# A two-block sequence layer on one core: table load, variances, setup work and gather lists moved

## The chip, the cores and the metric

The kernel runs on one core of a Trainium2 chip. The metric is device time in microseconds (us), from the start of the program to its end on that core; lower is better. Time before: 1360.0 us, the median of 3 runs (1358.4 to 1367.74).

## The reference

The input is x, 2048 tokens of 512 values, all float32. Two blocks follow, each added to x and normalized over its 512 values:

```python
x = L0_attn_x
x = _layernorm(x + _L0_attn_ref(x, ...), axis=-1)
x = _layernorm(x + _L0_ffn_ref(x, codebook, idx_gate, idx_up, idx_down), axis=-1)
```

The first block projects x to h (64 values a token), runs four layers and projects back:

```python
def body(h, p):
    y = silu(layernorm(h, l1w, l1b))
    y = sconv(y, pr + 1j * pi, lr + 1j * li)   # a complex decaying recurrence over the tokens
    h = h + y * scl
    y = layernorm(h, l2w, l2b)
    y = silu(einsum('bld,fd->blf', y, w1) + b1_)
    return (h + einsum('blf,df->bld', y, w2) + b2_, None)
```

The second block is a gated one, 512 to 1376 to 512, whose three weight matrices are looked up: each index names one of 8192 rows of 8 values of a codebook. `h = silu(x Wg) * (x Wu)`, and the output is `h Wd`.

## The kernel before

Every engine has its own program, written out by hand; semaphores (`wait_ge`, `then_inc`) order them. An engine works through its program in order, so an instruction that waits holds up all that is behind it on that engine. PE multiplies matrices, DVE is VectorE, ACT is ScalarE, POOL is GpSimd (here it only issues gathers), SP issues most DMAs.

**Looking up the gate and up weights.** The 1376 rows make 11 tiles of 128 (the last of 96). For each tile the indices are split into a low part (0 to 511) and a high part (0 to 15). `turn_parts` on PE transposes both, `keep_parts` on ACT copies the result to `parts_t` (three buffers), `parts_out` on SP writes them to memory, and `spread_parts` on SP reads one quad (four index columns) back, broadcast to all partitions, into `bc` (five buffers). SP's program writes parts 1 to 7, then broadcasts quad 7, then writes parts 8 to 10, then broadcasts quad 8 and on. For a quad, DVE compares `bc` with four columns of row numbers (`one_hots`, four instructions into one of two buffers), PE multiplies the codebook with these one-hots in eight products (`candidates`), and DVE keeps the candidate whose high part fits (`choose`). After four quads PE adds up a group (`add_up`), ACT copies it to the weights (`keep_picked`), DVE keeps the rounding rest (`keep_rest`). Quads 0 to 8 are handled in setup, two more in each slot, the other 284 in the gated part.

**Gathers.** The down weights, and a few groups of the gate weights (`POOLED`), come by indirect DMAs on POOL, 16 a block. The first 192 and one gate group's 16 are chained: within 16 gathers, POOL waits at three places (`BURSTS`) until the earlier ones have landed. The others are spread over the quads of the gated part by a table (`gathers_at`, read by `in_step`): so many gathers when a quad's candidates are done, from the eleventh quad of that part on (`FIRST_STEP`). A block of down weights is needed at `turn_down`, early in its tile.

**Setup (0 to about 90 us).** DVE's program builds angle tables by doubling (`double(0)` to `double(8)`; each squares a complex number and renormalizes it with `unit`), with `one_hots` and `choose` between the doublings, then layer matrices (`mix`, `turn`), whose end is `layer_made`. PE transposes x and projects it to h between the quads.

**Slots (about 90 to 280 us).** The four layers times four chunks of 512 tokens are 16 slots t. Several stages of different slots overlap in one slot: ACT's program is `square2(t-1)`, `root1(t)`, `root2(t-2)`, silu, `keep_picked`, `silus(t-2)`, `square1(t+1)`. DVE's is state copy, `add_mixed(t-1)`, `one_hots`, `xn` (it needs `root1`), `norm2`, `choose`, `add_back(t-3)` (it needs `ff_back` of PE), product, scan, product, `one_hots`, `choose`.
**Then** 16 tiles of projection back and normalization (about 280 to 340 us), the gated part (340 to 1290), whose tiles are gone through in pairs (down products run in the odd tile of a pair), and the last tile with the output.

## Time and profile before

| what | before |
|---|---|
| median of 3 runs | 1360.0 us (1358.4 to 1367.74) |
| the profiled execution | 1359.67 us |
| its span | 1357.9 us |
| PE busy | 1258.3 us (93%) |
| DVE busy | 1053.8 us (78%) |
| ACT busy | 272.3 us (20%) |
| POOL busy | 843.2 us (62%) |
| chain that ended last | PE 79%, DVE 9%, issue 6%, ACT 3% |

The span runs from the first to the last instruction; the execution's own time has 1.8 us more around it. A share of busy time is a mean over stages with different limits, so the stretches are read one by one below. In a row of the timeline, the bracket at the end says how long the engine was idle before it and which engine's work ended that.

### The profile page before, as it was taken

How to read it: one execution, taken by the hardware profiler on the slowest of the kernel's cores; microseconds unless marked ns; L12 is line 12 of the kernel's file. 1: busy time of each engine (PE TensorE's matmuls, PEld its weight loads, DVE VectorE, ACT ScalarE, POOL GpSimd, SP SyncE). 2: the span in 40 equal slices, each digit the busy share in tenths (PEclk: the TensorE clock that was granted, in tenths of full speed). 3: DMA queues.
4: the chain of work that ended last, by engine and by line, in shares of the span. 5: the costliest groups of instructions: out<-in, count | busy, mean ns of one | idle time of the engine just before them, and what ended most of it. 6: DMA issues, size and time to landing. Idle time of an engine off the chain costs nothing.

```text
span 1357.9 us, 20711 instructions
## 1 busy us (share of the span) xinstructions
PE 1258.3 (93%) x7362; PEld 925.9 (68%) x7362; DVE 1053.8 (78%) x2356; ACT 272.3 (20%) x461; POOL 843.2 (62%) x815
## 2 busy tenths in 40 slices
PE   6868899878999999999999999999999999989988
PEld 4544444435777777777776777777777777778766
DVE  3898788868898777888777888778888678877636
ACT  2316566566000000001000001000001000000015
POOL 3666666666477666776666766666776566667600
PEclk8969999999999999999999999999999999999989
DMA  9122222210344323333223433223444223433203
GB/s 229 26 70 55 44 44 50 47 19 6 91 98 89 74 64 75 89 89 89 67 68 77 89 89 88 65 66 81 89 89 87 59 66 88 88 70 69 43 1 124
DMA packets 94619, 98.79 MB, mean 73 GB/s; under 512 B 48109, under 2 KB 52981, under 8 KB 94518
## 3 DMA queue, kind: packets, MB, share of 16 engines
q1 hardware_dynamic: 64884, 89.16, 21.9%
q0 software_dynamic: 25600, 3.33, 8.3%
q10 hardware_dynamic: 4034, 4.98, 1.2%
q8 instruction: 60, 0.98, 0.3%
q14 instruction: 41, 0.34, 0.1%
HBM read 92.50 MB, written 4.90 MB: 72 GB/s over the span
## 4 chain that ended last, share of the span: by engine, by line
PE 79%; DVE 9%; issue 6%; ACT 3%; another core or an unknown queue 1%; ACTq 1%; DVEq 0%
PE cand L666 41%; PE bank L666 37%; DVE one_hot L1052 3%; DVE work L1036 2%; DVE chosen L1070 1%; DVE work L1300 1%; ACT L439 1%; PE cand L838 1%; DVE h L1262 0%; ACT work L439 0%; DVE h L1036 0%; ACT x L519 0%; PE bank L927 0%; DVE small L1036 0%
## 5 line engine op out<-in xcount | busy, mean ns | idle before, releaser
L408 POOL DMA_INDIRECT stage_down<-in_L_ffn_codebook,idx_down x688 | 721.2, 1048 | 385.0 <-issue 179.5
L666 PE MATMUL cand<-one_hot,book 128*128 128x512 f32 (+1 forms) x2592 | 662.2, 397 | 20.1 <-issue 10.6
L1052 DVE TENSOR_SCALAR one_hot<-bc,low_of 128x512 fp32r<-128x512 uint16 (+1 forms) x1296 | 541.9, 480 | 102.6 <-PE cand L666 54.5
L666 PEld LDWEIGHTS cand<-one_hot,book 128*128 128x128 f32 x2592 | 484.8, 190 | 154.0 <-issue 37.1
L666 PE MATMUL bank<-x1t_hi,w 128*128 128x512 f32 (+1 forms) x704 | 249.4, 408 | 5.7 <-DVE w L1036 4.1
L1070 DVE SCALAR_TENSOR_TENSOR chosen<-bc,high_of,cand 128x512 f32<-128x512 uint16 (+1 forms) x324 | 235.3, 726 | 21.0 <-remote 9.8
L666 PEld LDWEIGHTS bank<-x1t_hi,w 128*128 128x128 f32 (+1 forms) x704 | 130.5, 187 | 45.1 <-issue 11.6
L395 POOL DMA_INDIRECT stage_gate<-in_L_ffn_codebook,idx_gate x112 | 120.0, 1071 | 63.8 <-issue 31.3
L666 PE MATMUL bank<-x1t_lo,w 128*128 128x512 f32 (+1 forms) x352 | 142.6, 405 | 0.7 <-issue 0.6
L472 ACT ACTIVATE w<-bank 128x128 fp32r<-128x128 f32 (+1 forms) x88 | 24.1, 274 | 478.9 <-PE bank L666 331.3
L666 PE MATMUL bank<-chosen,adder 128*32 128x128 f32 (+1 forms) x2592 | 92.5, 274 | 10.7 <-issue 10.6
L1036 DVE TENSOR_TENSOR x<-x,bank 128x512 f32<-128x512 f32 x84 | 57.2, 681 | 57.3 <-PE bank L666 38.0
L666 PEld LDWEIGHTS bank<-chosen,adder 128*32 128x32 f32 x2592 | 66.8, 110 | 41.4 <-issue 32.5
L666 PE MATMUL bank<-wd,act_hi 128*128 128x512 f32 x272 | 86.6, 398 | 1.8 <-issue 0.8
L666 PEld LDWEIGHTS bank<-x1t_lo,w 128*128 128x128 f32 (+1 forms) x352 | 65.8, 187 | 22.3 <-issue 8.3
L610 ACT ACTIVATE prod<-bank 128x512 f32<-128x512 f32 (+1 forms) x44 | 26.3, 598 | 256.5 <-PE bank L666 187.5
L666 PEld LDWEIGHTS bank<-wd,act_hi 128*128 128x128 f32 x272 | 50.0, 188 | 17.5 <-issue 5.4
L617 ACT ACTIVATE act_hi<-prod 128x512 fp32r<-128x512 f32 x40 | 25.2, 631 | 168.2 <-DVE prod L1036 119.8
L666 PE MATMUL bank<-wd,act_lo 128*128 128x512 f32 x136 | 53.8, 395 | 2.4 <-issue 2.4
L666 PE MATMUL bank<-work,mean_p 128*128 128x512 f32 x72 | 41.0, 670 | 10.4 <-issue 9.6
L1036 DVE TENSOR_TENSOR prod<-prod,bank 128x512 f32<-128x512 f32 (+1 forms) x44 | 29.9, 680 | 25.0 <-PE bank L666 25.0
L666 PEld LDWEIGHTS bank<-work,mean_p 128*128 128x128 f32 x72 | 14.3, 215 | 32.0 <-issue 29.7
(176 smaller groups left out, 777.7 us busy)
## 6 DMA issues: line engine op xcount, KB each, us to landing
bc<-index_parts SPq DMA_DIRECT2D x292, 256.0 KB
stage_down<-in_L_ffn_codebook,idx_down POOLq DMA_INDIRECT x688
bc<-index_parts_rest SPq DMA_DIRECT2D x32, 192.0 KB
x<-in_L_attn_x ACTq DMA_DIRECT2D x4, 1024.0 KB, 9.1
out_x<-x SPq DMA_DIRECT2D x16, 256.0 KB, 2.0
stage_gate<-in_L_ffn_codebook,idx_gate POOLq DMA_INDIRECT x112
index_parts<-parts_t SPq DMA_DIRECT2D x20, 32.0 KB
w_in<-in_L_attn_W ACTq DMA_DIRECT2D x2, 256.0 KB
```

Source lines behind the costliest of these rows:

```text
L395: pool.indirect_dma_start(stage_gate[:, j * CS:(j + 1) * CS], None, a["L0_ffn_codebook"], bass.IndirectOffsetOnAxis(ap=idx_gate[:, n, j:j ...
L408: pool.indirect_dma_start(stage_down[k % RING][:, q, j * CS:(j + 1) * CS], None, a["L0_ffn_codebook"], bass.IndirectOffsetOnAxis(ap=idx_do ...
L439: return act.activation(dst, src, ACT.Abs_reciprocal_sqrt, bias=eps[0:dst.shape[0], :])
L472: act.activation(w[group % WRING][:, 0, 0:nw], bank[3 + group % 2][:, 0:nw], ACT.Copy).then_inc(s["picked_hi"], 1)
L610: act.activation(prod[0:n, c % 2, :], bank[0][0:n, :], ACT.Silu).then_inc(s["gate_silu"], 1)
L617: act.activation(act_of(k)[0][0:n, c * C:(c + 1) * C], prod[0:n, c % 2, :], ACT.Copy).then_inc(s["act_hi_made"], 1)
L666: return pe.matmul(dst, lhs, rhs, start=start, stop=stop)
L838: done = pe.transpose(turned_x1[tile % 3][:, k * P:(k + 1) * P], x[:, tile, k * P:(k + 1) * P], ident[:, :])
L1036: return v.tensor_tensor(o, x0, x1, op)
L1052: done = v.tensor_scalar(one_hot[quad % 2][:, q, 0:nw], bc[quad % BCS][:, 0:nw], low_of[:, q:q + 1], None, ALU.is_equal)
L1070: v.scalar_tensor_tensor(chosen[quad % CHOSEN][:, 0:nw], bc[quad % BCS][:, nw:2 * nw], high_of[:, 0:1], cand[cand_of(quad)][:, 0:nw], ALU. ...
L1300: v.tensor_tensor_scan(g, cols[:, l, DECAY:DECAY + 1].to_broadcast([P, C]), u, begin, ALU.mult, ALU.add).then_inc(s["scanned"], 1)
```

## The change

- `preload_act_table` puts the table load of Abs_reciprocal_sqrt behind `square1(t+1)`, at the end of a slot of ACT.
- The two variances take one half of the partitions each (`mean_p[0:D]`, `mean_p[D:P]`) with 1/64 in place of 1/128.
- In setup, ACT makes two of the four one-hots of quads 4 to 8 (`hots`: the distance with Abs, then Relu of one minus it), and the four `mix` matrices; `double` calls `unit` only for every third k.
- The chained gathers wait at two places of 16 instead of three (`BURSTS`), the steps begin at the tenth quad (`FIRST_STEP`), and in odd tiles, outside the down products, a quad that had one gather has two (`AT_PAIR`).

```diff
-    BURSTS = (0, 6, 11)
-    AT_QUAD, AT_SUMS = (1, 2, 2, 3), (3, 2, 3, 3)
-    FIRST_STEP = 11
+    BURSTS = (0, 8)
+    AT_QUAD, AT_PAIR, AT_SUMS = (1, 2, 2, 3), (2, 2, 2, 3), (3, 2, 3, 3)
+    FIRST_STEP = 10
     EARLY = 8
+
+    SHARED = range(4, EARLY + 1)
...
+            if quad in quads_of(k):
+                return AT_PAIR[quad % 4]
         return AT_QUAD[quad % 4]
...
+            def hots(quad):
+
+                place = one_hot[quad % 2]
+                before = 2 * (quad - SHARED[0])
+                act.wait_ge(s["hot_biases"], 2)
+                act.wait_ge(s[f"bc_in{quad % BCS}"], 16 * (quad // BCS + 1))
+                act.wait_ge(s["candidates"], quad - 1)
+                for n in range(2):
+                    act.activation(place[:, LT - 2 + n, :], bc[quad % BCS][:, 0:4 * P], ACT.Abs, bias=less_low[:, n:n + 1]
+                                   ).then_inc(s["distance_made"], 1)
+                for n in range(2):
+                    act.wait_ge(s["distance_made"], before + n + 1)
+                    act.activation(place[:, LT - 2 + n, :], place[:, LT - 2 + n, :].bitcast(F32), ACT.Relu, bias=one[:, 0:1], scale=-1.0
+                                   ).then_inc(s["act_hot_made"], 1)
+
...
+            for l in range(L):
+                done = act.activation(mix[:, l, :], centre[:, :], ACT.Copy, scale=cols[:, l, SC_LIN:SC_LIN + 1])
+            done.then_inc(s["mix_made"], 1)
             act.wait_ge(s["mag_made"], 1)
...
+            hots(4)
             act.wait_ge(s["eps_made"], 1)
             square1(0)
             for k in range(1, TILES):
                 keep_parts(k, bank[(k - 1) % 3])
                 if k == 5:
                     keep_picked(0)
+                if k in (2, 4, 8):
+                    hots({2: 5, 4: 6, 8: 7}[k])
+            hots(EARLY)
...
                 square1(t + 1)
+
+                act.preload_act_table(ACT.Abs_reciprocal_sqrt)
...
+                        if quad in SHARED and m == 0 and q >= LT - 2:
+                            pe.wait_ge(s["act_hot_made"], 2 * (quad - SHARED[0]) + q - (LT - 2) + 1)
...
+            pe.wait_ge(s["mix_made"], 1)
...
-                mm(bank[1][:, :], mean_p[:, :], sq1).then_inc(s["var1"], 1)
+                mm(bank[1][:, :], mean_p[0:D, :], sq1[0:D, :]).then_inc(s["var1"], 1)
...
-                mm(bank[2][:, :], mean_p[:, :], sq2[i % 2]).then_inc(s["var2"], 1)
+                mm(bank[2][:, :], mean_p[D:P, :], sq2[i % 2][D:P, :]).then_inc(s["var2"], 1)
...
-                for q in range(LT):
+                for q in range(LT - 2 if quad in SHARED else LT):
...
-            v.memset(mean_p[:, :], 1.0 / P).then_inc(s["means_made"], 1)
+            v.memset(mean_p[:, :], 1.0 / D).then_inc(s["means_made"], 1)
...
+
+                squared = (S[10], S[11]) if k % 3 == 2 else (cosp[:, :, k + 1], sinp[:, :, k + 1])
                 tt(S[0], cosp[:, :, k], cosp[:, :, k], ALU.mult)
                 tt(S[1], sinp[:, :, k], sinp[:, :, k], ALU.mult)
-                link(v.scalar_tensor_tensor(S[11], cosp[:, :, k], 2.0, sinp[:, :, k], ALU.mult, ALU.mult))
-                link(tt(S[10], S[0], S[1], ALU.subtract))
-                unit(k + 1, S[10], S[11])
+                link(v.scalar_tensor_tensor(squared[1], cosp[:, :, k], 2.0, sinp[:, :, k], ALU.mult, ALU.mult))
+                link(tt(squared[0], S[0], S[1], ALU.subtract))
+                if k % 3 == 2:
+                    unit(k + 1, S[10], S[11])
...
-                v.tensor_scalar(mix[:, l, :], centre[:, :], cols[:, l, SC_LIN:SC_LIN + 1], None, ALU.mult)
```

The order of instructions at three places. First ACT in an odd slot, before: from `square1` (L482) over `square2` (L531), the roots (L439) and the silu (L567) to the two silus (L553).

```order
L482 ACTIVATE work<-h 128x512 [waits var1,h_made]
L531 ACTIVATE work<-h 128x512 [waits var2,h_mid]
L439 ACT_TABLE_LOAD [waits normed1]
L439 ACTIVATE work<-bank,eps 128x512 [waits var1]
L439 ACTIVATE work<-bank,eps 128x512 [waits normed2,var2]
L567 ACT_TABLE_LOAD [waits scanned]
L567 ACTIVATE work<-work,cols 128x512 [waits normed1]
```

ACT at the same place now (the lines are L503, L559, L445, L595).

```order
L503 ACTIVATE work<-h 128x512 [waits var1,h_made]
L603 ACT_TABLE_LOAD
L559 ACTIVATE work<-h 128x512 [waits var2,h_mid]
L445 ACTIVATE work<-bank,eps 128x512 [waits normed1,var1]
L445 ACTIVATE work<-bank,eps 128x512 [waits normed2,var2]
L595 ACT_TABLE_LOAD [waits scanned]
L595 ACTIVATE work<-work,cols 128x512 [waits normed1]
```

The first load stands one place earlier, ahead of `square2`, and waits for nothing. Next, ACT in setup, before: the copies of parts 4 to 10 (L445, into `parts_t`), one weight copy (L472) among them, and the first root of slot 0.

```order
L445 ACTIVATE parts_t<-bank 128x256 [waits parts_out1,parts_turned]
L445 ACTIVATE parts_t<-bank 128x256 [waits parts_out2,parts_turned]
L472 ACTIVATE w<-bank 128x128 [waits summed]
L445 ACTIVATE parts_t<-bank 128x256 [waits parts_out0,parts_turned]
L445 ACTIVATE parts_t<-bank 128x256 [waits parts_out1,parts_turned]
L445 ACTIVATE parts_t<-bank 128x256 [waits parts_out2,parts_turned]
L445 ACTIVATE parts_t<-bank 128x256 [waits parts_out0,parts_turned]
L445 ACTIVATE parts_t<-bank 128x256 [waits parts_out1,parts_turned]
L439 ACT_TABLE_LOAD
L439 ACTIVATE work<-bank,eps 128x512 [waits var1]
```

The end of the same stretch of ACT now, from the copy of parts 7 on; L488 is Abs and L492 Relu, of quad 7 first and then of quad 8.

```order
L451 ACTIVATE parts_t<-bank 128x256 [waits parts_out1,parts_turned]
L451 ACTIVATE parts_t<-bank 128x256 [waits parts_out2,parts_turned]
L488 ACTIVATE one_hot<-bc,less_low 128x512 [waits candidates,bc_in2,hot_biases]
L488 ACTIVATE one_hot<-bc,less_low 128x512
L492 ACTIVATE one_hot<-one_hot,one 128x512 [waits distance_made] x2
L451 ACTIVATE parts_t<-bank 128x256 [waits parts_out0,parts_turned]
L451 ACTIVATE parts_t<-bank 128x256 [waits parts_out1,parts_turned]
L488 ACTIVATE one_hot<-bc,less_low 128x512 [waits candidates,bc_in3,hot_biases]
L488 ACTIVATE one_hot<-bc,less_low 128x512
L492 ACTIVATE one_hot<-one_hot,one 128x512 [waits distance_made] x2
L445 ACT_TABLE_LOAD
L445 ACTIVATE work<-bank,eps 128x512 [waits var1]
```

Between the copies, and between the last copy and the root, four instructions a quad are new (quads 5 and 6 likewise, behind parts 2 and 4). Third, POOL's first chained gathers, before.

```order
L408 DMA stage_down<-in_L_ffn_codebook,idx_down 128x8 [waits index_down_in]
L408 DMA stage_down<-in_L_ffn_codebook,idx_down 128x8 x5
L408 DMA stage_down<-in_L_ffn_codebook,idx_down 128x8 [waits down_in0]
L408 DMA stage_down<-in_L_ffn_codebook,idx_down 128x8 x4
L408 DMA stage_down<-in_L_ffn_codebook,idx_down 128x8 [waits down_in0]
L408 DMA stage_down<-in_L_ffn_codebook,idx_down 128x8 x4
L408 DMA stage_down<-in_L_ffn_codebook,idx_down 128x8 [waits down_in0]
```

And POOL's first chained gathers now.

```order
L414 DMA stage_down<-in_L_ffn_codebook,idx_down 128x8 [waits index_down_in]
L414 DMA stage_down<-in_L_ffn_codebook,idx_down 128x8 x7
L414 DMA stage_down<-in_L_ffn_codebook,idx_down 128x8 [waits down_in0]
L414 DMA stage_down<-in_L_ffn_codebook,idx_down 128x8 x7
L414 DMA stage_down<-in_L_ffn_codebook,idx_down 128x8 [waits down_in0]
```

A wait stands after every eighth gather instead of after the sixth, eleventh and sixteenth.

## Rows read from the trace of the kernel before

**Rows 1.** Busy time by stretches: stretch, length, busy us by engine, PE clock, DMA.

```profile
204.00:238.00 34.00, 31.44 (x157) 16.62 (x156) 28.56 (x53) 20.75 (x29) 22.44 (x21) 1.00 0.22 50
...
800.00:900.00 100.00, 99.26 (x616) 77.88 (x615) 77.34 (x164) 8.76 (x19) 64.22 (x62) 1.00 0.34 74
```

**Rows 2.** Timeline of DVE in setup: start, length, line, what, count; renormalization; a mix.

```profile
36.12 0.63 DVE L1036 TENSOR_TENSOR small<-small 128x4 f32<-128x4 f32 x4
...
37.30 0.17 DVE L1036 TENSOR_TENSOR work<-tab,cosp 128x8 f32<-128x8 f32 x1
...
86.09 0.29 DVE L1211 TENSOR_SCALAR mix<-centre,cols 128x128 f32<-128x128 f32 x1
```

**Rows 3.** Timeline from the index parts to slot 0.

```profile
66.83 0.66 ACT L445 ACTIVATE parts_t<-bank 128x256 uint16<-128x256 f32 x2 [6.37 <-remote]
...
79.16 0.73 DVE L1070 SCALAR_TENSOR_TENSOR chosen<-bc,high_of,cand 128x512 f32<-128x512 uint16 x1
79.29 3.78 PE L666 MATMUL cand<-one_hot,book 128*128 128x512 f32 x8 [3.73 <-DVE one_hot L1052]
...
83.94 1.17 SPq L298 DMA_DIRECT2D index_parts_rest<-parts_t  x2
...
85.21 32.03 SPq L292 DMA_DIRECT2D bc<-index_parts  x10
...
89.43 1.68 DVE L1052 TENSOR_SCALAR one_hot<-bc,low_of 128x512 fp32r<-128x512 uint16 x4
...
93.42 0.68 DVE L1036 TENSOR_TENSOR work<-h,work 128x512 f32<-128x512 f32 x1
...
95.77 0.74 DVE L1036 TENSOR_TENSOR work<-work,tab 128x512 f32<-128x512 f32 x1
```

**Rows 4.** The page's groups of instructions and of DMA issues (last: us to landing).

```profile
L472 ACT ACTIVATE w<-bank 128x128 fp32r<-128x128 f32 (+1 forms) x88 | 24.1, 274 | 478.9 <-PE bank L666 331.3
...
out_x<-x SPq DMA_DIRECT2D x16, 256.0 KB, 2.0
```

**Rows 5.** Timeline of an odd slot (t = 9).

```profile
196.77 0.14 DVE L1277 COPY state<-bank 128x1 f32<-128x1 f32 x1
...
197.02 1.10 PE L666 MATMUL bank<-work,mean_p 128*128 128x512 f32 x2 [0.40 <-issue]
...
197.55 2.42 PE L666 MATMUL cand<-one_hot,book 128*128 128x512 f32 x8
...
198.20 1.28 ACT L439 ACT_TABLE_LOAD   x1
...
199.81 1.88 PE L666 MATMUL bank<-work,w2t 128*128 128x512 f32 x4
...
200.21 0.74 DVE L1036 TENSOR_TENSOR work<-h,work 128x512 f32<-128x512 f32 x1 [1.10 <-issue]
...
202.40 0.74 DVE L1262 SCALAR_TENSOR_TENSOR h<-bank,cols,h 128x512 f32<-128x512 f32 x1
```

**Rows 6.** Groups of DVE in 122.5 to 278 us: busy, mean | idle before, releasers.

```profile
L1262 DVE SCALAR_TENSOR_TENSOR h<-bank,cols,h 128x512 f32<-128x512 f32 x13 | 9.7, 746 | 11.6 <-remote 6.4 <-PE bank L666 5.3
...
L1036 DVE TENSOR_TENSOR work<-h,work 128x512 f32<-128x512 f32 x13 | 9.1, 703 | 14.4 <-issue 7.8 <-ACT work L439 6.6
```

**Rows 7.** Groups of ACT in the same stretch.

```profile
L567 ACT ACTIVATE work<-work,cols 128x512 f32<-128x512 f32 x13 | 10.6, 813 | 0.2
L531 ACT ACTIVATE work<-h 128x512 f32<-128x512 f32 x13 | 8.2, 633 | 51.1 <-DVE h L1036 35.6 <-issue 15.5
```

**Rows 8.** Timeline of PE: two variances back to back; one spread.

```profile
132.41 1.88 PE L666 MATMUL bank<-work,mean_p 128*128 128x512 f32 x4
...
201.67 1.13 PE L666 MATMUL bank<-work,w1t 64*128 64x512 f32 x4
```

**Rows 9.** POOL: the chained gathers as a group (9 to 359 us); the first stepped one.

```profile
L408 POOL DMA_INDIRECT stage_down<-in_L_ffn_codebook,idx_down x192 | 200.1, 1042 | 127.6 <-DMA stage_down<-in_L_ffn_codebook,idx_down 73.8 <-issue 47.5 <-DMA idx_down<-in_L_ffn_idx_down 6.2
...
368.97 1.05 POOL L408 DMA_INDIRECT stage_down<-in_L_ffn_codebook,idx_down  x1 [10.33 <-PE cand L666]
```

More of the change, by code:

```diff
@@ L179, in build @@
         high_of = sb("high_of", [P, 1])
+        less_low = sb("less_low", [P, 2])
+        one = sb("one", [P, 1])
         one_hot = [sb(f"one_hot{b}", [P, LT, 4 * P], F32R) for b in range(2)]
@@ L263, in build @@
             parts_turned parts_kept parts_out0 parts_out1 parts_out2 turned_x x_kept turned_w w_kept rows_turned cols_made sums_made b1_made bout_sum bout_made
-            h_sum h_begun phase_sqrt phase_tanh q_made mag_made link layer_made book_made
+            h_sum h_begun phase_sqrt phase_tanh q_made mag_made link mix_made layer_made book_made
             sq1_made var1 rs1_made normed1 silu_made turned_back scanned damped rotated state_kept mixed h_mid
@@ L267, in build @@
             attn_out x_added stats_made aggregated rstd_made shift_made x1_made x1_turned x1_hi x1_lo
-            bc_in0 bc_in1 bc_in2 bc_in3 bc_in4 one_hot_made candidates chosen_made summed picked_hi picked_lo
+            bc_in0 bc_in1 bc_in2 bc_in3 bc_in4 hot_biases distance_made act_hot_made one_hot_made candidates chosen_made summed picked_hi picked_lo
             gate_in down_in0 down_in1 down_in2 turned_down w_hi w_lo gate_made up_made gate_silu product act_hi_made act_lo_made
@@ L1094, in _ @@
             v.scalar_tensor_tensor(centre[:, :], ident[:, :], -1.0 / D, perm[:, :], ALU.add, ALU.add).then_inc(s["centre_made"], 1)
+            v.memset(one[:, :], 1.0).then_inc(s["hot_biases"], 1)
+            v.tensor_scalar(less_low[:, :], iota_low[:, LT - 2:LT], -1.0, None, ALU.mult).then_inc(s["hot_biases"], 1)
             v.tensor_copy(low_of[:, :], iota_low[:, :])
```

## The prediction

> **What bounds the kernel now.** I read the busy time by stretches first, then the timeline of the two stretches that the change touches (setup, and the sixteen slots of the state-space layers), then the idle time by groups of instructions there, and last the places where the gathers wait. In a stretch of the gated part PE is busy for 99.26 of 100 us; in a stretch of the slots PE is at 31.44 of 34 and VectorE (DVE) at 28.56 [rows 1]. So the gated part (about 340 to 1290 us) is PE's, its matrix products stay, and the question is how much earlier it can begin. It begins where the slots and the sixteen tiles behind them end, and the slots begin where setup ends.
>
> In setup the first normalization of slot 0 (`xn`) starts at 93.42 us and the product behind it at 95.77 [rows 3]. In front of it stands DVE work (angle tables, one-hots, layer matrices, done at 89.43) and beside it a chain: index parts transposed on PE, copied on ScalarE (ACT), written by SP, and read back as the broadcast that the next one-hot compares. In a slot DVE waits twice: for the reciprocal root, 14.4 us over 13 slots, 1.1 in each; and for the product that `ff_back` signals, 11.6 us in all, mostly in slots with even t, where PE puts a group's sums (`add_up`) ahead of that product [rows 6]. The first wait is plain in an odd slot: the table load runs from 198.20 to 199.48, the root follows, and DVE, idle for 1.10 us, starts `xn` at 200.21 [rows 5].
>
> **The change, part by part.**
>
> *Table load behind `square1`.* The load of 1.28 us leaves the stretch between `square2` and `root1` and falls into ACT's idle time ahead of `square2`. The root could then start at 198.2 and, at the 0.73 from 199.48 to 200.21, release `xn` at 198.9; DVE is busy until 200.21 - 1.10 = 199.1 and starts it then [rows 5]. What is late next differs by slot.
> - t = 1, 2: no `ff_back` yet; the silu and its product move with the root. 1.1 each: 2.2 us.
> - Odd t from 3 on: PE ends the `ff_back` product at 199.81 + 1.88 = 201.69, and DVE reached its addition at 202.40 [rows 5]. Without the 1.10 DVE arrives at 201.3 and waits for PE until about 201.75: 0.65 saved. That holds for six slots (3, 5, 9, 11, 13, 15; in 7 PE is late already): 3.9 us.
> - Even t from 4 on: the addition already waits for PE [rows 6]. DVE arriving earlier saves nothing: 0.
>
> *Means over half the partitions.* Both halves of `h` hold the same values, so 64 rows and 1/64 give the same mean; `variance1` uses the lower rows, `variance2` the upper. The two products of one `spread`, each on its own half, take 1.13 us together; two full-height variances back to back take 1.88 [rows 8]. Where the two variances follow each other without a wait, the pair should cost 0.75 less. That is so only where no state copy stands between them (t = 4, 8, 12); in the others `variance2` waits for DVE's copy, as the idle 0.40 ahead of it at 197.02 shows [rows 5]. These three are even slots that wait for PE: 3 x 0.75 = 2.25 us. The slots together: 2.2 + 3.9 + 2.25 = 8.35 us. The Trainium skill, TensorEngine Tiling (Array Packing), Key Properties, speaks against this part: it states that a change of tiling mode drains TensorE. No row here shows a drain by itself, nor a lone half-height product; that is the third rival.
>
> *Lighter setup on DVE.* A skipped renormalization saves the stretch from 36.12 to 37.30 less one dependent step of about 0.2: 1.0 us [rows 2], six times. Two one-hots of four less in quads 4 to 8 save half of 1.68, 0.84 each [rows 3]; the four `mix` products 0.29 each at most, 0.2 start to start [rows 2]. Together 6 + 4.2 + 0.8 = 11 us of DVE. Little of it is on the path, because the work goes to ACT, whose queue holds the copies of the index parts.
>
> *What ACT gets.* One quad's share is two `Abs` and two `Relu` with a pointer each. No row shows them. Bounds: the square without a pointer, 0.633, and the silu with two, 0.813 [rows 7]; I take the middle, 0.72, less 0.07 overlap: 2.65 us a quad (2.3 to 3.0). The Trainium skill, ScalarE: Activation LUTs, What ACT_TABLE_LOAD costs, has 280 ns + 0.833 ns a column with one pointer, less 93 ns back to back, an estimate of 2.45 us a quad; by it the sum below would be 0.6 us better, and the two rows on either side agree with it. The four `mix` copies (0.274 each, as the copy of the same size [rows 4]) stand ahead of copies that feed PE; I count 0.5 us of them.
>
> Now the queues in order. The copy of parts 4 starts at 66.83 after a wait of 6.37 [rows 3]; I put it at 67.3. Behind it now comes a quad's share (2.65), then parts 5, at 70.7, and SP's writes of parts 5 to 7 at 1.17 a tile [rows 3]: the broadcast of quad 7, queued behind them on SP, leaves at about 74.3. Its landing has bounds of 2.0 us (the output's tiles of the same size [rows 4]) and 4.2 (85.21 to 89.43, where nothing waited [rows 3]); I take 2.5, nearer to the row of the same size: 76.8. One-hots of half length, then `chosen` of quad 6 at 77.7 against 79.16: 1.5 earlier. The layer matrices end at 89.43 - 1.5 - 0.8 = 87.1. On ACT the share of quad 7, waiting for the same broadcast, ends at 79.5, and parts 9 and 10 queue behind it; on PE the six products of quad 7 that wait for it take 2.8 at the slow pace of 3.78 for eight, and the transposes of parts 10 queue behind those. Parts 10 reach SP 0.87 later, as from 83.07 to 83.94 now [rows 3]: 83.2. Broadcast 8 leaves at 84.5 and lands at 87.0, the share of quad 8 is done at 89.65, the table load at 90.95, and 0.73 later `xn` of slot 0 starts, at 91.7 instead of 93.42; the product behind it, after the silu's load and the silu, at about 94 instead of 95.77. I count 1.5 us.
>
> *Gathers.* The 192 chained ones wait for 73.8 us [rows 9], in 35 places (three per 16, but the first), 2.1 each. Two bursts instead of three per 16 leave out 12: up to 25 us less. POOL was idle for 10.33 us before its first gather by steps at 368.97 [rows 9], and slots that end 10 us earlier with a first step one quad earlier ask for less than both together. So the cover holds and I cost it at nothing; without it the first steps would start some us late, with no reader before quad 129. The one more gather at some quads of odd tiles makes the lists end 8 quads sooner; by the lists each tile's last gather stays 16 or more quads ahead of its transpose. POOL's work is not on PE's path: 0.
>
> **The sum.** The profiled execution took 1359.67 us (span 1357.9 and 1.8 around it), 0.3 below the median of the three runs. 1359.67 - 8.35 - 1.5 = 1349.8: I predict **1350 us**.
>
> **Rivals.**
> *The slots belong to PE.* PE is busy for 31.44 of 34 us [rows 1]; if what looks like DVE's turn in odd slots is PE's modelled end, and the variances do not overlap, only t = 1, 2 gain: 1359.67 - 2.2 - 1.5 = 1356. Against it: in the odd slot DVE did not wait for PE at 202.40 [rows 5].
> *Setup follows DVE.* If the wait of 6.37 [rows 3] shrinks, the broadcasts come in time and DVE's savings behind quad 3 count: two renormalizations (2.0), four half sets of one-hots (3.4), `mix` (0.8), less 1 for the copies of `mix`: 5.2 instead of 1.5, and 1346. With even slots shortened too, 1343.
> *Half-height products cost more.* A lone full-height variance lets the candidates begin 0.53 us later (197.02 to 197.55 [rows 5]); should a lone half-height one hold PE as long as the pair does, 1.13 [rows 8], that is 0.6 for each of 36 variances, 21.6 us, and the 2.25 are lost: 1350 + 2.25 + 21.6 = 1374, slower than before. It decides from (8.35 - 2.25 + 1.5) / 36 = 0.21 us a product. Against it: `spread` goes to half height and back in every slot from t = 2, and its 1.13 for two is hardly more than the 1.10 at 197.02 for one. The skill's drain, named above, would act here; how long it takes no run here shows.
>
> **How the numbers follow.** Forecast 0.53, PE 0.17, setup by DVE 0.2, half height 0.1. The forecast's own range is 1346 to 1354: landing 2.0 to 4.2 twice (1 better to 3.4 worse), ACT's share 2.3 to 3.0 three times (1 each way), odd slots 0.4 to 0.7 each. 1343 to 1360 leaves out the last rival and what lies below 1343, about 0.2. One per cent, 13.6 us, is about what a measurement of this kernel can tell from no change. Below 1346.4 lie most of the second rival and a little of the forecast: 0.25. Above 1373.6 lies a good half of the third: 0.07. Between: 0.68.
>
> **What would show it.** In the profile after: the load right behind `square1`, no DVE wait ahead of `xn`, and a wait of 0.3 to 0.5 ahead of the `ff_back` addition in odd slots; four variance products in 1.1 us at t = 4, 8, 12; `xn` of slot 0 near 91.7; idle POOL ahead of the first stepped gather. It is wrong if the candidates begin later behind a variance than by 0.53 us, if the root of slot 0 waits behind the share of quad 8 beyond 93, or if the gated part changes its length by over 3 us.

## The result, and the profile after

The changed kernel takes 1377.9 us (median), the kernel before 1360.0: a ratio of 1.0116 (1.0092 to 1.0141), slower by 1.2%, where 1350 us, 0.7% faster, was predicted. Later runs were made on chips where the kernel before takes 1360 to 1379 us, so each experiment is read as a ratio to the kernel before on its own chip.

| what | before | after |
|---|---|---|
| the profiled execution | 1359.67 us | 1384.46 us |
| its span | 1357.9 us | 1382.7 us |
| PE busy | 1258.3 us | 1273.2 us |
| DVE busy | 1053.8 us | 1042.0 us |
| first addition of the mixed state (setup ends) | 100.99 us | 121.66 us |
| last one (slots end) | 279.40 us | 303.78 us |
| from there to the end | 1078.5 us | 1078.9 us |

Setup became 20.7 us longer (1.5 shorter was predicted), the slots 3.7 longer (8.35 shorter was predicted), and the rest kept its length. The three together are the 24.8 us between the spans. The profiled execution of the kernel after is 6.6 us above its median and that of the kernel before 0.3 below, so the two profiles lie further apart than the medians (17.9 us).

The page of the kernel after, busy time of the engines, and PE's granted clock in 40 slices, in tenths of full speed:

```profile
PE 1273.2 (92%) x7362; PEld 928.2 (67%) x7362; DVE 1042.0 (75%) x2308; ACT 284.5 (21%) x485; POOL 844.4 (61%) x815
...
PEclk7968999999999999999999999999999999999999
```

Busy time by stretches of the kernel after, the first in setup, the others as in [rows 1]:

```profile
68.00:102.00 34.00, 12.32 (x28) 6.62 (x29) 13.02 (x32) 7.87 (x17) 23.33 (x24) 0.62 0.15 24
204.00:238.00 34.00, 32.69 (x161) 16.60 (x162) 29.43 (x54) 21.03 (x28) 22.98 (x22) 1.00 0.24 56
800.00:900.00 100.00, 98.40 (x634) 76.24 (x633) 80.05 (x174) 8.93 (x20) 69.54 (x66) 1.00 0.38 85
```

The stretch 68 to 102 us is where it went: PE is busy for 12.32 us, DVE for 13.02, and only POOL works on. The same clock times of the kernel before had PE at 20.54 and DVE at 31.75. Timeline of the kernel after from the first group's sums to slot 0, beside [rows 3] (dots stand for rows left out, here and below):

```profile
66.27 1.08 PE L696 MATMUL bank<-chosen,adder 128*32 128x128 f32 x32
...
68.27 0.37 ACT L451 ACTIVATE parts_t<-bank 128x256 uint16<-128x256 f32 x1
...
72.53 0.94 POOL L414 DMA_INDIRECT stage_down<-in_L_ffn_codebook,idx_down  x1 [1.49 <-DMA stage_down<-in_L_ffn_codebook,idx_down]
...
84.01 0.94 POOL L414 DMA_INDIRECT stage_down<-in_L_ffn_codebook,idx_down  x1 [1.58 <-DMA stage_down<-in_L_ffn_codebook,idx_down]
...
84.50 0.38 ACT L451 ACTIVATE parts_t<-bank 128x256 uint16<-128x256 f32 x1 [15.86 <-remote]
...
84.93 0.48 PE L706 MATMUL bank<-ident,idx_low 128*128 128x128 f32 x1 [8.58 <-ACT parts_t L451]
...
90.14 0.75 DVE L1103 SCALAR_TENSOR_TENSOR chosen<-bc,high_of,cand 128x512 f32<-128x512 uint16 x1 [16.04 <-PE cand L696]
...
104.30 1.16 SPq L304 DMA_DIRECT2D index_parts_rest<-parts_t  x2
...
108.99 0.88 DVE L1085 TENSOR_SCALAR one_hot<-bc,low_of 128x512 fp32r<-128x512 uint16 x2
...
113.63 0.69 DVE L1069 TENSOR_TENSOR work<-h,work 128x512 f32<-128x512 f32 x1 [1.52 <-ACT work L445]
...
115.76 0.69 DVE L1069 TENSOR_TENSOR work<-work,tab 128x512 f32<-128x512 f32 x1 [0.72 <-ACT work L595]
```

The 32 small products of `add_up` (columns of `chosen` summed through `adder`) are on record from 66.27 to 67.35. Their semaphore `summed`, by the trace's semaphore events, rises at 84.43, 17.08 us later. The transposes of parts 4 stand right behind them on PE; their semaphore rises at 84.47, and their copy on ACT, which needs nothing else by then, waits for 15.86 us and starts at 84.50. From there the delay is passed on whole: parts 4 are copied 17.7 us later than in [rows 3], parts 10 written 20.4 later (104.30 for 83.94), and `xn` of slot 0 starts 20.2 later (113.63 for 93.42). POOL issues a run of eight gathers from 61.28 to 71.03 us and another from 72.53 to 82.43, without a pause inside; the sums' semaphore rises 0.42 us into the third run, which begins at 84.01.

The Trainium skill, Perfetto Trace Analysis, Tensor Engine Instruction (MATMUL, LD_WEIGHTS), says that TensorE's end in a profile is computed from the instruction's size and not observed. The trace agrees: the recorded end is 17.08 us too early here. When a recorded end matters, look at what the next engine that needs it waits for.

The same was in the kernel before, smaller. There the sums were recorded from 61.73 to 62.81, and the semaphore rose at 66.77, 3.96 late. The copy's wait of 6.37 in [rows 3] was this stall, not a late transpose.

### The profile page after: what moved, and what is told of

It is laid out like the page before. It is cut to its first block, busy times and chain, and to the rows that moved or that the text cites. A ratio compares the mean times of both kernels' runs of the same rounds, so it can differ in the third digit from the quotient of the medians.

```text
span 1382.7 us, 20689 instructions
## 1 busy us (share of the span) xinstructions
PE 1273.2 (92%) x7362; PEld 928.2 (67%) x7362; DVE 1042.0 (75%) x2308; ACT 284.5 (21%) x485; POOL 844.4 (61%) x815
## 4 chain that ended last, share of the span: by engine, by line
PE 83%; issue 6%; DVE 4%; ACT 3%; another core or an unknown queue 2%; ACTq 1%; DMA 0%; SPq 0%; DVEq 0%
PE cand L696 42%; PE bank L696 40%; DVE one_hot L1085 2%; DVE work L1069 1%; DMA bc<-index_parts 0%; SPq L304 0%; PE cand L871 0%; DVE work L1337 0%; DVE chosen L1103 0%; ACT x L547 0%; ACT xt L459 0%; ACT one_hot L488 0%; PE bank L960 0%; DVE x L1069 0%
## 5 line engine op out<-in xcount | busy, mean ns | idle before, releaser
L1085 DVE TENSOR_SCALAR one_hot<-bc,low_of 128x512 fp32r<-128x512 uint16 (+1 forms) x1286 | 536.0, 479 | 113.2 <-PE cand L696 62.3
L696 PE MATMUL bank<-chosen,adder 128*32 128x128 f32 (+1 forms) x2592 | 95.3, 273 | 14.0 <-issue 13.9
L696 PEld LDWEIGHTS bank<-x1t_lo,w 128*128 128x128 f32 (+1 forms) x352 | 65.7, 187 | 20.7 <-issue 7.2
L696 PE MATMUL bank<-work,mean_p 64*128 64x512 f32 x72 | 39.4, 749 | 10.3 <-issue 7.2
L696 PE MATMUL bank<-work,w2t 128*128 128x512 f32 x64 | 34.3, 662 | 2.0 <-issue 2.0
```

Source lines behind the costliest of these rows:

```text
L696: return pe.matmul(dst, lhs, rhs, start=start, stop=stop)
L1085: done = v.tensor_scalar(one_hot[quad % 2][:, q, 0:nw], bc[quad % BCS][:, 0:nw], low_of[:, q:q + 1], None, ALU.is_equal)
```

## Experiments

All edits are to the changed kernel unless the text says before. "Setup" is the time of the first addition of the mixed state, "slots" the time from it to the last, "late" how long the first sums' semaphore rises behind their recorded end.

**The gathers or ACT's share: four undone parts.** First the five quads' one-hots go back to DVE (the calls `hots(...)` on ACT go too):

```diff
-    SHARED = range(4, EARLY + 1)
+    SHARED = range(0)
```

> The changed kernel with all one-hots back on VectorE; ScalarE keeps the mix copies, everything else stays changed. In the changed kernel's profile PE issues the 32 products of the first group's sums (add_up) from 66.27 us, and their semaphore is raised only at 84.43; ScalarE, VectorE and PE wait for it in a ring, and the normalization of slot 0 comes 20 us later than before. Theory A (ScalarE's share of the one-hots shifts the index copies and their writes against the first sums, and makes the stall): the first sums are done within 5 us, slot 0's normalization starts at 93 to 96 us, and the time falls to 1355 to 1363. Theory B (bursts of eight gathers stall PE): nothing changes in setup, 1374 to 1382. Theory C (a stall by chance, in some executions only): about 1374 to 1382 too, with a stall of any length.

Measured: 1.0151 (1.0103 to 1.0198); setup 109.3, slots 174.7. The first sums' 32 products are held within their record here (70.24 to 73.28 us; in most profiles it is 1.08 long), and the whole stays slower than before. ACT's share alone is not the cause, but setup fell from 121.7, where Theory B expected no change.

```diff
-    BURSTS = (0, 8)
+    BURSTS = (0, 6, 11)
-    FIRST_STEP = 10
+    FIRST_STEP = 11
-            if quad in quads_of(k):
-                return AT_PAIR[quad % 4]
```

> The changed kernel with the gathers of before: three bursts per sixteen, first step at the eleventh quad, no extra gather at quads of odd tiles. Theory A (ScalarE's share makes the stall of the first sums): the stall stays at 12 to 20 us and the time at 1374 to 1382. Theory B (bursts of eight gathers make it): the first sums are done within 5 us and the time is 1355 to 1363.

Measured: 0.9983 (0.9948 to 1.0019); setup 100.1, slots 167.2, late 3.12. All of the loss is gone with the old gathers.

```diff
-mm(bank[1][:, :], mean_p[0:D, :], sq1[0:D, :])
+mm(bank[1][:, :], mean_p[:, :], sq1)
```

(and the same for `variance2`, with 1/128 in `mean_p`)

> The changed kernel with the two variance products over all 128 rows again (weights 1/128). In the changed kernel the sixteen slots take 182.1 us from the first addition of the mixed state to the last, before 178.4, and TensorE's granted clock is at half for 30.8 us between 120 and 330 us against 10.2 before. Theory D (the half-height products are what lowers the clock, or drain PE): the slots come down to 173 to 176 us and the time to 1368 to 1373. Theory A for the slots (they are only a row of late sums, and half height saves 0.75 us where two variances stand together): 183 to 186 us, and the time 1377 to 1383.

Measured: 1.0134 (1.0076 to 1.0192); setup 121.4, slots 167.8, late 11.26. Half height is not what cost the 20 us of setup. The slots of this profile are 14.3 us shorter, as Theory D said and more, but the time did not fall (see "The slots as a sum").

```diff
-                act.preload_act_table(ACT.Abs_reciprocal_sqrt)
```

> The changed kernel without the early table load; the load stands behind square2 again. If the early load saves what undisturbed slots show (10.76 us against 11.1 before, about 0.35 us in each of sixteen): the time rises by 5 us, 1380 to 1386. If the load is hidden anyway or the savings are eaten by late sums: 1375 to 1380.

Measured: 1.0245 (1.0212 to 1.0279); setup 123.3, slots 185.6, late 14.48. Beside the changed kernel's 1.0116, from another chip, the early load is worth about 1.3% here, more than either expectation allowed.

**Is it the length of the run of gathers?** The kernel before with nothing but two bursts of eight for its 6, 5 and 5; and the changed kernel with `BURSTS` alone set back:

```diff
 # the kernel before
-    BURSTS = (0, 6, 11)
+    BURSTS = (0, 8)
```

> The kernel before with one edit: the chained gathers in two bursts of eight instead of three of six, five and five. Theory E (longer bursts by themselves delay setup): the first addition of the mixed state starts at 108 us or later instead of 101, and the time is 0.6 to 1.5 per cent above before. Theory F (the longer bursts hurt only where ScalarE also holds a share of the one-hots, since then the writes of the index parts fall together with the first sums and the gathers): setup moves by less than 4 us, and the time is within 0.4 per cent of before.

> The changed kernel with three bursts per sixteen again, but with its first step at the tenth quad and its extra gather at quads of odd tiles. With all gathers as before the ratio was 0.998. Theories E and F (the bursts are the cost): 0.993 to 1.002, setup at 100 us. Theory G (the schedule of steps in the gated part costs): 1.006 to 1.014.

Measured: before with eights 1.0109 (1.0041 to 1.0178), setup 109.6; changed with the old bursts 1.0 (0.9966 to 1.0034), setup 100.2, slots 164.3. One line alone makes the kernel before as slow as the changed one. PE and ACT of the former, in their timelines:

```profile
66.59 1.08 PE L666 MATMUL bank<-chosen,adder 128*32 128x128 f32 x32
...
73.39 0.66 ACT L445 ACTIVATE parts_t<-bank 128x256 uint16<-128x256 f32 x2 [8.06 <-PE bank L676]
```

The stall is 5.65 us; with the share on ACT and the bursts of eight together it is 11 to 17. So the bursts of eight alone cost 8.6 us of setup (101.0 to 109.6; 109.3 in the changed kernel without the share), and the share, which costs nothing with the old bursts, adds another 12 to 14 where they stand (121.4 to 123.3). These are single profiles, and one with the old bursts reached 109.5 as well (the version kept, below); the whole time with the eights, 1.1% more over four runs, does not hang on one.

To see the sums without gathers, POOL waits for the end of setup's DVE work before its first one; and the opposite, the kernel before with all 16 in a row:

```diff
+            pool.wait_ge(s["layer_made"], 1)
 # the kernel before, apart
-    BURSTS = (0, 6, 11)
+    BURSTS = (0,)
```

> The changed kernel, its first gather held until the layer matrices are made (a wait on POOL, nothing left out). In the ten profiles so far a group's sums whose 32 products are issued while no gather is near raise their semaphore 0.04 us behind the last product's modelled end (26 of 26); with gathers near, 397 of 784 come more than 0.3 us late, up to 17.08. Theory H (the gathers in flight hold PE up at the sums): without gathers in setup the first sums come 0.04 us late, and the first addition of the mixed state starts at 85 to 98 us instead of 121.7, though ScalarE keeps its share; the whole takes longer, 1400 to 1450 us, since the chain of gathers ends some 85 us later than the 306.7 and the gated part waits for it. Theory I (ScalarE's share alone makes the long stall): first sums late by 8 to 17 us, setup at 115 to 122 us.

> The kernel before, its chained gathers in one burst of sixteen with no wait inside. Dose of theory H: the first addition of the mixed state, at 98 to 101 us with three bursts and 109.6 with two, starts at 118 us or later, with sums late by more than 6 us, and the slots take more than 185 us. If it is only the chain's total length that matters, which shrinks again: setup at 98 to 105 and the time at or below before.

Measured, one run each: held 1412.15 us, setup 95.4, late 0.04; sixteen 1580.67 us, setup 332.9, late 87.82 (behind a record that is itself spread from 146.75 to 185.51 us). Holding them costs more later: 1144.3 us lie behind the slots, 1092.5 in a run of the unchanged kernel (below). PE and POOL of the held kernel, in their timelines:

```profile
59.89 1.08 PE L697 MATMUL bank<-chosen,adder 128*32 128x128 f32 x32
...
84.26 1.30 POOL L415 DMA_INDIRECT stage_down<-in_L_ffn_codebook,idx_down  x1 [81.09 <-DVE turn L1251]
```

Stretches of the kernel with sixteen, while its chained gathers run and behind them, and ACT's timeline there:

```profile
204.00:272.00 68.00, 4.25 (x8) 2.09 (x8) 0.00 (x0) 0.00 (x0) 48.06 (x51) 0.50 0.06 3
400.00:500.00 100.00, 92.68 (x409) 49.62 (x409) 87.61 (x163) 65.13 (x86) 0.00 (x0) 1.00 0.15 48
```

```profile
278.95 0.39 ACT L445 ACTIVATE parts_t<-bank 128x256 uint16<-128x256 f32 x1 [116.51 <-remote]
```

With gathers in a row PE gets through 4.25 us of work in 68; with none it is busy for 92.68 of 100 and every sum ends 0.04 us behind its record. So setup grows with the length of the run: none 95.4, four 96.5 and 97.2 (below), 6/5/5 98.3 to 109.5 in eleven profiles, eight 109.3 to 123.3 in five, sixteen 332.9. Most of these are one profile to a kernel.

**Shorter runs, and what then comes later.**

```diff
-    BURSTS = (0, 8)
+    BURSTS = (0, 4, 8, 12)
```

> The changed kernel with four bursts of four gathers per sixteen. Theory H with a dose (the more gathers stand in the queue at once, the longer a stall): setup at 96 to 100 us, slots at 160 to 165, but the chain ends at 355 to 370 us, and the gated part's first quads wait or stall more: the time 0.998 to 1.008 of before. If the dose does not matter below eight: as with three bursts, setup 100, slots 164 to 167.

Measured: 1.0105 (1.0057 to 1.0153); setup 97.2 and slots 165.0 are the shortest pair up to here, but quads 64 to 80 take 92.5 us (51 in the kernel before). The 192 chained gathers of down weights end at 360.6 (before 330.9), and from 396 to 439 us POOL issues some 35 stepped ones in a row to catch up. PE and POOL there:

```profile
432.52 0.80 PE L696 MATMUL bank<-chosen,adder 128*32 128x128 f32 x17
...
434.19 0.27 PE L696 MATMUL bank<-chosen,adder 128*32 128x128 f32 x1 [0.88 <-issue]
...
436.31 0.37 PE L696 MATMUL bank<-chosen,adder 128*32 128x128 f32 x1 [1.84 <-issue]
...
437.98 0.94 POOL L414 DMA_INDIRECT stage_down<-in_L_ffn_codebook,idx_down  x1 [0.30 <-issue]
...
439.10 0.37 PE L696 MATMUL bank<-chosen,adder 128*32 128x128 f32 x1 [2.42 <-issue]
...
440.50 0.37 PE L696 MATMUL bank<-chosen,adder 128*32 128x128 f32 x1 [1.03 <-issue]
...
442.60 0.37 PE L696 MATMUL bank<-chosen,adder 128*32 128x128 f32 x1 [0.33 <-issue]
...
442.86 1.23 POOL L414 DMA_INDIRECT stage_down<-in_L_ffn_codebook,idx_down  x1 [3.94 <-remote]
444.00 0.64 PE L696 MATMUL bank<-chosen,adder 128*32 128x128 f32 x4 [1.03 <-issue]
```

Of the sums' 32 products, 1.08 us long in most places, some come one by one here: 2.1 to 2.8 us apart while POOL issues, 0.7 to 1.4 apart in its pause from 438.92 to 442.86. The expectation's 0.998 to 1.008 was missed by a little.

Next POOL waits for its own landings after every fourth gather in the gated part too, with fours in the chain and then with the old bursts and full-height means (the gathers of the gate groups get the same wait):

```diff
+   if begun + j and (begun + j) % 4 == 0:
+       pool.wait_ge(s[f"down_in{k % RING}"], 16 * (k // RING * KT * JD + begun + j))
```

> The changed kernel with four bursts of four per sixteen, and in the gated part too a wait of POOL for its own landings after every fourth gather. Without that wait (bursts of four) POOL fell behind its steps, issued 35 gathers in a row from 396 to 439 us, and quads 64 to 80 took 92.5 us instead of 51.7. Theory H with a dose (an unbroken run of gathers holds PE up at the sums, a pause lets it go on): quads 64 to 80 take 51 to 60 us, and the time falls from 1.0105 to 0.98 to 0.995. Theory J (PE waits there for the gathered rows that come too late): still 85 us or more, and 1.005 or more, since pauses make the gathers later.

> The changed kernel with three bursts per sixteen, full-height means, and POOL's wait for its landings after every fourth gather in the gated part. With three bursts and no such wait the state mixing is 10 to 15 us ahead of before at quad 40, and 6 to 17 us of that are lost between quads 44 and 56 (ratio 0.996). Theory H: quads 48 to 56 take 22 to 25 us as before, and the time is 0.983 to 0.992, better than both kernels. Theory J: 30 us or more there, and 0.994 to 1.000.

Measured: 1.1024 (1.0973 to 1.1076) and 1.0922 (1.0882 to 1.0962). The stall at quads 64 to 80 is gone (50.0 us), as is that of quads 48 to 56 (23.8), so Theory H had the quads right; but the times are far above both forecasts, as PE later waits for rows that POOL fetches too slowly. The waits of PE in the second of them, 340 to 1440 us (sum, count, longest):

```profile
PE bank L764 <- DMA stage_gate<-in_L_ffn_codebook,idx_gate: 69.2, 5, 25.7
PE bank L964 <- DMA stage_down<-in_L_ffn_codebook,idx_down: 53.6, 2, 50.7
```

Last, the old bursts in setup only, with full-height means:

> The changed kernel with full-height means, three bursts per sixteen in the first six sixteens (about until setup ends) and two bursts of eight behind them. Setup should come at 98 to 103 us as with three bursts. If the bursts of eight cost in the slots too (163.6 to 167.2 us with three bursts in four profiles, 167.8 to 185.6 with two in five): slots at 168 to 182, chain done at 315 to 325 us, and the time 0.995 to 1.005. If the burst's cost is all in setup: slots 164 to 168 and the time 0.985 to 0.993, better than both kernels.

Measured: setup 105.5 and slots 162.8, so in this profile the bursts of eight cost the slots nothing; the two times that can be compared, 1370.35 and 1387.76 us beside 1377.93 before, decide nothing.

**The other parts, with the old gathers.** Full-height means, and these with the one-hots on DVE as well:

> The changed kernel with the gathers of before and the means over all 128 rows; left of the change are the early table load and the lighter setup. If the half-height products are worth nothing or cost a little (undisturbed slots of 10.5 us with full height against 10.7 with half height in the profiles): 0.990 to 0.998. If the half height is worth the 2.25 us that were counted for it: 0.999 to 1.003.

> The same without ScalarE's share of the one-hots: left are the early table load, the mix copies on ScalarE and the skipped renormalizations. If ScalarE's share gains (1.5 us were counted for all of setup, nearly all of it through this share): 0.1 to 0.4 per cent slower than with it. If the share only adds waits in ScalarE's queue: equal or up to 0.3 per cent faster, setup at or below 100 us.

Measured: 0.9963 (0.9932 to 0.9993), setup 103.0, slots 166.3; and 0.9967 (0.9934 to 0.9999), setup 100.7, slots 163.6. With the old bursts ACT's share makes no difference that can be measured. Then the kernel before as it is, and with one part of the change each:

> The kernel before, unchanged, for its profile beside the runs of this chip. With the first addition of the mixed state at 101 us and slots of 178.4 us as in its first profile, the part behind the slots, 1078.5 us there, should be 1090 to 1100 here, since all kernels of these runs have 1096 to 1106 there and the times of before on this chip are some 12 to 15 us longer. If it is 1078 again, the quicker slots are given back at the start of the gated part in all the others.

> The kernel before with the early table load alone. The prediction counted 2.2 + 3.9 = 6.1 us for it in the slots, 1.10 in slots 1 and 2, 0.65 in six odd slots, nothing in even slots from 4 on. By the undisturbed slots of the profiles since (10.5 and 11.2 to 11.8 us with it, 11.1 and 12.4 without) it is 0.6 in odd slots and 0.7 in even ones as well, some 10 us, of which the start of the gated part gives back what it loses between quads 44 and 56 (6 to 17 us in four profiles). So: slots at 164 to 170 us, quad 40 about 10 us earlier, the time 0.994 to 1.000. If the 6.1 were right and stayed: 0.9955.

> The kernel before with half-height variance products alone. The prediction counted 2.25 us (four products of two variances in 1.13 instead of 1.88, in three slots), and as a rival 0.6 us lost in each of 36. In the changed kernel's profile four stand in 1.13 at 157.28 us, and a lone pair takes 1.09 to 1.12 as before, so no drain is seen: 0.998 to 1.001. If half height costs 0.2 us a slot (10.7 and 11.9 against 10.5 and 11.8 in undisturbed slots): 1.001 to 1.003.

Measured: unchanged, one run of 1372.11 us, setup 98.3, slots 179.5, and 1092.5 behind them. Early load alone 0.9947 (0.9924 to 0.997), 7.3 us faster, slots 170.9. Half height alone 1.0018 (0.999 to 1.0047): nothing measured, slots 174.5.

The version that keeps what was worth it, with the old gathers, full-height means and the one-hots on DVE (early load, `mix` on ACT and the skipped renormalizations stay):

> The parts of the change that gained, on the gathers of before: the early table load, the mix copies on ScalarE and the skipped renormalizations; means over all rows, one-hots on VectorE. A ratio of 0.9967 with an interval that just reaches below one was measured in three rounds: 0.993 to 0.999 again, better than both kernels by a little. If the start of the gated part gives everything back: 0.999 to 1.002.

Measured: 0.9936 (0.9907 to 0.9964), 8.8 us faster than the kernel before and so than the changed one too. Its setup was 109.5 with sums 7.03 late, its slots 164.2.

## Why the prediction was wrong, step by step

**The step that failed** is the last of the change's parts: "POOL's work is not on PE's path: 0". I looked at whose data is waited for: no reader of the gathered rows is near. That much held. POOL's waits for landings in the chain fell by 28.8 us (73.8 to 45.0, "up to 25" by the step), its chain ended 24 us sooner, and it was idle ahead of the first stepped gather:

```profile
L414 POOL DMA_INDIRECT stage_down<-in_L_ffn_codebook,idx_down x192 | 201.0, 1047 | 102.4 <-issue 51.2 <-DMA stage_down<-in_L_ffn_codebook,idx_down 45.0 <-DMA idx_down<-in_L_ffn_idx_down 6.2
...
392.05 1.13 POOL L414 DMA_INDIRECT stage_down<-in_L_ffn_codebook,idx_down  x1 [62.59 <-PE cand L696]
```

(kernel after: the group at 9 to 330 us, and the timeline.) But POOL's work holds PE up without PE reading any of it. Over 20 profiles, sums with no gather beside them rose 0.04 to 0.05 us behind their record in 48 of 48 cases; with gathers beside them 855 of 1571 were over 0.3 us late (the mean of all 1571 is 1.0), 21.8 at most, the 87.82 apart. Undoing the bursts brought the 20 us of setup back, and the bursts alone cost 8.6 us of setup in their profile and 1.1% of the time, so it is shown that the longer runs of gathers are the cause; the rest of the 20.7 us needs ACT's share as well. That PE gets on in POOL's pauses, which the change made fewer, is in part argued: of 94 sums in the chains of 19 profiles (all but the one with sixteen) that were over 1.5 us late, 47 rose in a pause or within 0.7 us behind it, which is 28% of that time, and 47 rose inside a run. What PE waits for, and whether it is POOL's issuing or the transfers that hold it, the traces don't show; that stays open.

**Setup.** The forecast of 1.5 us better drowned in this stall. ACT's new work had the size that I took, 0.71 each for `Abs` and `Relu` where I took 0.72; the `mix` copies took 390 ns, not the 274 of the row that I took them from (groups of ACT, 30 to 112 us, kernel after):

```profile
L488 ACT ACTIVATE one_hot<-bc,less_low 128x512 fp32r<-128x512 uint16 x10 | 6.6, 713 | 5.9 <-DMA bc<-index_parts 5.9
L492 ACT ACTIVATE one_hot<-one_hot,one 128x512 fp32r<-128x512 f32 x10 | 6.6, 710 | 0.0
...
L524 ACT ACTIVATE mix<-centre,cols 128x128 f32<-128x128 f32 x4 | 1.3, 390 | 0.0
```

With the old bursts setup was 100.1, 100.2 and 103.0 with the share, 100.7 and 109.5 without, 101.0 and 98.3 in the kernel before: the 11 us of DVE's work that were removed show in none of these. The sums' lateness moves setup by more, so the rival "Setup follows DVE" is not borne out. Where the first sums were 0.04 us late with either setup, it was 98.3 in the kernel before and 95.4 in the held one, which had no gathers there; so a gain of up to 2.9 us without the stall can't be told from the missing gathers.

**The early load** was right. DVE's wait ahead of `xn` went from 14.4 to 0.4 us, and the wait ahead of the `ff_back` addition grew from 11.6 to 21.0 (DVE's groups, 145.7 to 302.4 us, kernel after, beside [rows 6]):

```profile
L1299 DVE SCALAR_TENSOR_TENSOR h<-bank,cols,h 128x512 f32<-128x512 f32 x13 | 9.8, 750 | 21.0 <-remote 12.3 <-issue 4.6 <-PE bank L696 4.0
...
L1069 DVE TENSOR_TENSOR work<-h,work 128x512 f32<-128x512 f32 x13 | 8.9, 683 | 0.4 <-issue 0.4
```

Alone it brought 7.3 us (4 to 10), against the 2.2 + 3.9 = 6.1 that I counted. The "0" for even slots was too small: by their additions, the odd slots 9, 11 and 13 went from 11.1 and 11.2 us to 10.5 and 10.6 (version kept), and the even ones from between 11.7 and 12.9 to between 11.2 and 11.8. The rival "The slots belong to PE", 2.2 in all, fell. The end of an odd slot after (t = 9, beside [rows 5]) and the beginning of the next show the wait ahead of the `ff_back` addition, 0.71 for the expected 0.3 to 0.5, the load at the slot's end, and `xn` without a wait:

```profile
225.77 0.75 DVE L1299 SCALAR_TENSOR_TENSOR h<-bank,cols,h 128x512 f32<-128x512 f32 x1 [0.71 <-issue]
...
228.64 1.28 ACT L603 ACT_TABLE_LOAD   x1
...
231.61 1.09 PE L696 MATMUL bank<-work,mean_p 64*128 64x512 f32 x2 [0.21 <-issue]
232.63 2.13 PE L696 MATMUL cand<-one_hot,book 128*128 128x512 f32 x8
...
233.61 0.68 DVE L1069 TENSOR_TENSOR work<-h,work 128x512 f32<-128x512 f32 x1
```

**Half height** missed in size. Where two variances follow each other, first in the timeline of the kernel before and then of the kernel after:

```profile
133.73 2.43 PE L666 MATMUL cand<-one_hot,book 128*128 128x512 f32 x8
```

```profile
157.28 1.13 PE L696 MATMUL bank<-work,mean_p 64*128 64x512 f32 x4
158.34 0.97 PE L696 MATMUL cand<-one_hot,book 128*128 128x512 f32 x3
```

The four products last 1.13 as expected, and the candidates start 1.06 behind their start. But behind a full-height pair (132.41 [rows 8]) they start after 1.32, not after the recorded 1.88, which reaches past the next start. So PE saves 0.26, not 0.75. And a lone `variance2` now holds the candidates up for 1.02 us (231.61 to 232.63) where a full-height one takes 0.53, as in the version kept; that was one of the signs of being wrong that I named:

```profile
195.78 1.10 PE L690 MATMUL bank<-work,mean_p 128*128 128x512 f32 x2 [0.38 <-issue]
196.31 1.50 PE L690 MATMUL cand<-one_hot,book 128*128 128x512 f32 x4
```

That is the rival "Half-height products cost more" in kind, 0.49 of its 0.6 us, but at some 10 places and not 36, as it is paid only where a full-height product is next. The Trainium skill, TensorEngine Tiling (Array Packing), Key Properties, has this drain at a change of mode; the trace agrees, with 0.49 us for a variance. By the additions of the profiles with the early load, the slots 4, 8 and 12 mostly take 10.7 us with half height and 11.2 with full height, the odd ones from 5 to 13 mostly 10.7 and 10.5. So three slots gain 0.5 each and the others lose about 0.2, which is the nothing that was measured. This rival's time of 1374 us lies near the measured 1377.9 by luck: half height alone gave 1.0018.

**The slots as a sum.** In the changed kernel and its variants with the old gathers (the paced one apart) they took 163.6 to 167.2 us, 11 to 16 shorter than 178.4 and 179.5, more than the 8.35; with the early load alone 170.9. In the kernel after they took 182.1: between 121.7 and 303.8 us TensorE's granted clock was at half (1.2 GHz) for 25.9 us (before 6.8 in its slots), each time beside or up to 6 us behind sums that rose 2.3 to 5.5 us late. (From 120 to 330 us it was at half for 37.5 us, not for the 30.8 that an expectation above says.) With full-height means and the bursts of eight it was at half for 3.4 us, and the slots took 167.8. Four profiles have the early load and bursts of eight in the slots: 162.8 and 167.8 with full height, 174.7 and 182.1 with half height. So half height may cost there what it doesn't with the old gathers; no run sets this apart, and the times, 1.0134 with full height for 1.0116 with half, don't show it.

**The gated part.** It kept its length in the kernel after, 1078.9 for 1078.5, as predicted. The shorter slots of the kernels with old gathers were partly given back there: the changed one with the old bursts had 1106.5 behind its slots against 1092.5 of the unchanged one (on chips where the kernel before takes 1375.7 and 1377.9 us), as the quads come sooner and the gathers do not. Its quads 40 to 56 took 63.8 us (46.7 in the kernel before), and DVE waits there (timeline):

```profile
376.55 1.68 DVE L1085 TENSOR_SCALAR one_hot<-bc,low_of 128x512 fp32r<-128x512 uint16 x4 [3.21 <-remote]
...
385.06 1.67 DVE L1085 TENSOR_SCALAR one_hot<-bc,low_of 128x512 fp32r<-128x512 uint16 x4 [6.18 <-remote]
```

In the kernel after, POOL sits idle for 62.59 us, until 392.05, while these quads run from 362.6 to 409.2, and they take 46.7. So the cover probably had a second price that I did not see: chained gathers that run into the gated part slow its first quads. That is argued from where gathers and lost time lie; no run changes this alone.

## What to carry to other kernels

An edit on an engine off the critical path costs nothing only if that engine's work does not slow the engine that sets the path; look in the trace for a wait whose releaser was, by its record, long done, as the 6.37 of [rows 3] was. On this kernel, runs of indirect gathers from POOL are to be short while PE sums small products, but the pauses have to be paid for: fours in the chain were slower over the whole (1.0105), and a wait for landings after every fourth gather of the gated part cost 9 to 10%. Time won ahead of a stage lasts only if what feeds that stage keeps up.

## What the runs showed of the hardware that was not expected

Unbroken runs of gathers by POOL held PE up: setup's first sums, mostly 1.08 us of recorded work, ended 0.04 to 7.0 us late with runs of 6, 5 and 5, up to 17.1 with eight, 87.8 with sixteen, and 0.04 with none. PE's records hid it, in their ends and in the starts of what follows (transposes recorded at 67.45 that were done at 84.47 by their semaphore). A half-height variance (two products of 512 columns) ahead of a full-height product holds that up for 0.49 us longer than a full-height variance.
